# Where the FFN's bias is added: TensorE's accumulator or GpSimd on the residual

## The edit

The bias is no longer a product of TensorE. It is loaded in full precision to all 128 partitions (FB, 128x256), and GpSimd adds it to the residual XR in place, once for each half of a block, after ScalarE has normalised that half. The add of half 0 stands behind the clip in slot 14, that of half 1 between the two tap adds of slot 1, two blocks later. VectorE's last add of a half waits for it. The split of the bias and its three small transfers go.

```diff
-        FBP = sb("FBP", [3, D], BF16)
+        FB = sb("FB", [P, D])
...
+        n_pool = Steps(sem("n_pool"), "bias0 bias1", lead=1)
...
-            sync.dma_start(FB, f_b.rearrange("(a n) -> a n", a=1)).then_inc(ld_o, 16)
+            sync.dma_start(FB[:, :], f_b.rearrange("(a n) -> a n", a=1).broadcast_to([P, D])).then_inc(ld_o, 16)
...
             def c_out(b, i):
+                dve.wait_ge(n_pool.sem, n_pool.after(f"bias{i}", b))
                 dve.wait_ge(c_pe.sem, c_pe.after(f"ffn{i}", b))
                 v_.tensor_tensor(XR[i], psG, XR[i], ALU.add).then_inc(c_dve.sem, 1)
...
-                    if v == 3 and not c:
-                        bias_parts()
...
+            def c_bias(b, i):
+
+                if b == 0 and i == 0:
+                    pool.wait_ge(ld_o, N_O * 16)
+                pool.wait_ge(n_act.sem, n_act.after(f"norm{i}", b))
+                x = XR[i].rearrange("p (s d) -> p s d", s=2)
+                g_.tensor_tensor(x, x, FB[:, :].unsqueeze(1).broadcast_to([P, 2, D]), ALU.add
+                                 ).then_inc(n_pool.sem, 1)
...
+                    if v == 1 and tail:
+                        c_bias(b - 2, 1)
                     if v == 14 and c:
                         q_scale(b - 1, 0)
                         q_clip(b - 1, 0)
+                        c_bias(b - 1, 0)
...
             q_clip(NBLK - 2, 1)
             q_times(NBLK - 2, 1)
+            c_bias(NBLK - 2, 1)
...
             for i in range(2):
+                c_bias(NBLK - 1, i)
                 q_scale(NBLK - 1, i)
                 q_clip(NBLK - 1, i)
                 q_times(NBLK - 1, i)
...
                 for s in range(2):
                     dst = psG[:, s * D:(s + 1) * D]
-                    mm(dst, ONESB[:, :], FBP[:, :], start=True, stop=False)
                     for k in range(KT):
                         for part in range(3):
-                            x = mm(dst, XQT[:, s * KT + k, :], WQT[:, k, part, :], start=False,
+                            x = mm(dst, XQT[:, s * KT + k, :], WQT[:, k, part, :], start=k == 0 and part == 0,
                                    stop=k == KT - 1 and part == 2)
```

More of the change, by code:

```diff
@@ L90, in build @@
         IDB = sb("IDB", [P, P], BF16)
-        ONESB = sb("ONESB", [3, P], BF16)
         SELH = sb("SELH", [P, P])
@@ L163, in build @@
         FS = sb("FS", [P, 3, 2 * NQB + 1])
-        FB = GZ[1][0:1, 0, 0:D]
-        FBS = sb("FBS", [1, 3, D], BF16)
-        FBR = GZ[1][0:1, 1, :].rearrange("p (a d) -> p a d", a=2)
         ps = [ctx.enter_context(nc.psum_tensor(f"ps{i}", [P, 2, 512], F32)) for i in range(4)]
@@ L177, in build @@
         psGb = psG.bitcast(BF16)[:, 0:512]
-        ld_const, ld_fb, ld_rc = sem("ld_const"), sem("ld_fb"), sem("ld_rc")
+        ld_const, ld_rc = sem("ld_const"), sem("ld_rc")
         ld_sel, ld_o, ld_f = sem("ld_sel"), sem("ld_o"), sem("ld_f")
@@ L197, in build @@
                                     "p1 r1 p2 r2 p3")
-        r_dve = Steps(sem("r_dve"), "b1 s1 b2 s2 b3")
         o_act = Steps(sem("o_act"), "tanh down up")
@@ L233, in build @@
         blk = ctx.enter_context(nc.Block())
-        N_CONST, N_SEL, N_O, N_CX, N_CW = 6, 2 * NSUB, 3, 4, 4
+        N_CONST, N_SEL, N_O, N_CX, N_CW = 5, 2 * NSUB, 3, 4, 4
         N_RC = 8
@@ L386, in body @@
                         store_c(b - 2, 1)
[L387 to L390, removed]
                     if v >= 2 and FRONT[v - 2] not in ("X", "Z"):
@@ L664, in o_parts @@
                 o_then(v_.tensor_copy(WQT[:, :, 2, :], r), "p3")
[L666 to L676, removed]
             def body(b, p, a=True, c=True, tail=True, ln=True):
@@ L821, in _ @@
             g_.memset(POW[:], -0.5).then_inc(zeroed, 1)
-            for steps in (a_pool, h_pool, c_pool, q_pool, r_pool):
+            for steps in (a_pool, h_pool, c_pool, q_pool, n_pool, r_pool):
                 pool.sem_inc(steps.sem, steps.turns(0))
@@ L1065, in _ @@
             act.dma_start(IDB[:, :], constb[:, 0:P]).then_inc(ld_const, 16)
-            act.dma_start(ONESB[:, :], constb[0:3, 640:768]).then_inc(ld_const, 16)
             act.wait_ge(ld_f, 32)
@@ L1607, in first @@
                     if v == 17 and c:
-                        if not tail:
-                            pe.wait_ge(ld_fb, 48)
                         c_linear(b - 1, 0)
```

## The computation

```python
x = L0_attn_u                                           # (2, 4096, 256) float32
x = x + _L0_attn_ref(_layernorm(x), ...)                # state-space layer: projections, conv, scan
x = x + _L0_ffn_ref(_layernorm(x), weight, bias, delta_w, delta_act)

def _L0_ffn_ref(x, weight, bias, delta_w, delta_act):
    x_q = mxfp4_pseudo_quant(x, delta_act)              # blocks of 32, four-bit values and a scale
    w_q = mxfp4_pseudo_quant(weight, delta_w.reshape(-1, 1))
    return jnp.einsum('bsd,od->bso', x_q, w_q) + bias
```

## Baseline

| what | value |
|---|---|
| time, median of 3 (lowest to highest) | 1868.48 us (1864.9 to 1870.42) |
| the profiled execution's own time | 1866.58 us |
| span of the profiled execution | 1864.8 us |
| PE busy | 1654.1 us (89%) |
| DVE busy | 1383.8 us (74%) |
| ACT busy | 1335.8 us (72%) |
| POOL busy | 1210.9 us (65%) |
| chain that ended last | PE 43%, DVE 20%, ACT 17%, POOL 10%, issue 6% |

### Profiler output for the unedited kernel

The page is one execution under the profiler, slowest core; times in us unless marked ns, Lnnn a source line. Parts: engine busy times, 40 slices in busy tenths (PEclk is TensorE's granted clock), DMA queues, the critical chain, the costliest instruction groups (busy, mean ns, idle before and its releaser), DMA issues.

```text
span 1864.8 us, 83282 instructions
## 1 busy us (share of the span) xinstructions
PE 1654.1 (89%) x36194; PEld 1348.9 (72%) x36194; DVE 1383.8 (74%) x2623; ACT 1335.8 (72%) x2398; POOL 1210.9 (65%) x1208
## 2 busy tenths in 40 slices
PE   3888999999899999989999998999999999999963
PEld 2676877777777777777778777777877777787741
DVE  4676878787787878778787877878787777878652
ACT  5866787776778777677877777777777777777640
POOL 2454676757667675867767586776758677675743
PEclk8898999999999999999999999999999999999985
DMA  6010202121020212202021210202121020212111
GB/s 159 22 25 13 82 19 82 29 70 40 22 80 25 82 29 55 56 23 82 23 82 28 64 47 22 82 23 83 28 74 39 21 82 23 71 28 72 27 36 47
DMA packets 174052, 92.98 MB, mean 50 GB/s; under 512 B 78585, under 2 KB 169466, under 8 KB 173690
## 3 DMA queue, kind: packets, MB, share of 16 engines
q1 hardware_dynamic: 172420, 87.28, 16.8%
q10 hardware_dynamic: 1270, 0.38, 0.1%
HBM read 51.43 MB, written 36.18 MB: 47 GB/s over the span
## 4 chain that ended last, share of the span: by engine, by line
PE 43%; DVE 20%; ACT 17%; POOL 10%; issue 6%; SPq 2%; DMA 2%; ACTq 0%; POOLq 0%; DVEq 0%
PE ps L1411 23%; DVE TAP L517 5%; PE ps L1466 5%; ACT TAP L1108 5%; PE ps L1394 4%; PE ps L1443 3%; DVE CC L514 3%; PE ps L1454 3%; ACT BB L1100 3%; PE ps L1481 3%; POOL BB L830 2%; POOL CC L830 2%; DVE BB L514 2%; ACT CC L1100 2%; DVE MM L539 2%
## 5 line engine op out<-in xcount | busy, mean ns | idle before, releaser
L1411 PE MATMUL ps<-UT,WALL 128*128 128x260 f16 x6912 | 871.5, 276 | 52.1 <-DVE TAP L517 50.3
L1411 PEld LDWEIGHTS ps<-UT,WALL 128*128 128x128 f16 x6912 | 651.3, 98 | 178.7 <-DVE TAP L517 62.6
L830 POOL TENSOR_TENSOR BB<-BB,TAP 128x512 f32<-128x512 f32 x256 | 326.8, 1277 | 330.4 <-DVE TAP L517 326.5
L830 POOL TENSOR_TENSOR CC<-CC,TAP 128x512 f32<-128x512 f32 x256 | 326.2, 1274 | 141.1 <-DVE TAP L517 139.5
L517 DVE SCALAR_TENSOR_TENSOR TAP<-ps,PAR,TAP 128x512 f32<-128x512 f32 x544 | 403.8, 742 | 0.0
L1100 ACT ACTIVATE BB<-ps,PAR 128x512 f32<-128x512 f32 x256 | 199.5, 779 | 249.1 <-PE ps L1411 247.3
L1108 ACT ACTIVATE TAP<-ps,PAR 128x512 f32<-128x512 f32 x544 | 372.7, 685 | 2.8 <-POOL CC L830 2.8
L514 DVE SCALAR_TENSOR_TENSOR CC<-ps,PAR,CC 128x512 f32<-128x512 f32 x256 | 191.9, 750 | 183.9 <-ACT TAP L1108 182.9
L514 DVE SCALAR_TENSOR_TENSOR BB<-ps,PAR,BB 128x512 f32<-128x512 f32 x256 | 191.8, 749 | 152.2 <-ACT TAP L1108 148.0
L1100 ACT ACTIVATE CC<-ps,PAR 128x512 f32<-128x512 f32 x256 | 200.5, 783 | 95.3 <-PE ps L1411 94.2
L1466 PEld LDWEIGHTS ps<-CC,BB 64*64 64x64 f32 x8192 | 145.4, 134 | 96.1 <-issue 96.0
(11 more groups left out here) (155 smaller groups left out, 2144.7 us busy)
## 6 DMA issues: line engine op xcount, KB each, us to landing
yo_d<-YSB SPq DMA_DIRECT2D x256, 64.0 KB
LNU<-in_L_attn_u SPq DMA_DIRECT2D x16, 512.0 KB, 4.9
yd_d<-YSB SPq DMA_DIRECT2D x256, 32.0 KB
EU<-ecs_d SPq DMA_DIRECT2D x32, 256.0 KB
YDO<-yo_d SPq DMA_DIRECT2D x128, 64.0 KB
YDO<-yd_d SPq DMA_DIRECT2D x32, 256.0 KB
EU<-in_L_attn_u SPq DMA_DIRECT2D x16, 512.0 KB
out<-XRB SPq DMA_DIRECT2D x32, 256.0 KB, 2.2
```

Source lines behind the costliest of these rows:

```text
L830: g_.tensor_tensor(dst, dst, TAP[tile][:, :], ALU.add).then_inc(f_pool.sem, 1)
L1411: i = mm(dst, w[:, k, wp, :], utp[:, k, up, cols], start=n == 0, stop=n == KT * len(PARTS) - 1, skip_group_check=quadrant)
```

## Forecast, written ahead of the run

The chain was taken to move between engines: TensorE in slot 7, ScalarE then VectorE around slots 14 to 17. Sum: 1868.5 - 5.9 + 7 - 0.4, about 1869 us, range 1859 to 1880.

## Timing with the edit

Change in run time: +0.43%.

The changed kernel takes 1874.19 us (median of 7; 1872.63 to 1875.93) against 1868.24 us before: ratio 1.0043, 95% interval 1.0025 to 1.0062. It is slower by 0.4%, which is little but clear of the noise.

What follows compares the result with a forecast made beforehand.

Steps and rivals of the forecast that it cites:

- The products removed: Slot 7: two bias products per half leave TensorE's chain, 0.42 us a block, 5.9 us over some 14 blocks; slot 17 nothing.
- GpSimd's added 41 us: 32 GpSimd adds of about 1.28 us fit a 3.96 us gap (half 0) and a wait for VectorE (half 1).
- The add holds VectorE: After the clip, half 0's add holds VectorE's rounding, and the tap sum TensorE waits for, some 1.2 us.
- The delayed projection: TensorE's projection starts near 923.95, releasing ScalarE at about 925.55 instead of 925.05: about 0.5 us, 7 us over 14 blocks.
- The strongest way to slower: Rounding's delay passes whole through GpSimd's slots 15 to 17: 1.2 us times 14 less 5.9, 1879 us; slower given 0.30.
- Start and end cancel: Setup saves about 1 us of splitting; the end pays 1.28 us for an add, saves about 0.7 us on last products.

## Looking back

### Why the prediction was near but forecast no change

The main cause: in slot 14 of a block's 18 slots the bias add on GpSimd starts just as VectorE begins to round, holds the first rounding step (the mask) for 1.1 us, and so lengthens a wait of TensorE from 1.64 to 2.74 us, after which TensorE's clock falls to 1.2 GHz in 13 of 14 blocks. With the same adds on GpSimd and the first one started after the rounding, the kernel took 1855.1 us, ratio 0.9956 to before; as changed it took 1874.2 us, ratio 1.0043.

- *The products removed give 0.42 us a block in slot 7, nothing in slot 17.* Right in place, a little small: 0.52 us a block by the trace, 7.3 us over 14 blocks. With the two products put back on TensorE, slot 7 returned to its old length.
- *GpSimd's added 41 us are nearly free.* Right: 40 us more of busy time, and once the first add of a block stands after the rounding, nothing is lost in slots 14 to 16.
- *The add holds VectorE by some 1.2 us.* Right: the mask took 1.52 us instead of 0.42, and the tap sum behind it came 1.11 us late. The Trainium skill, "SBUF — State Buffer", section "Who interferes with whom", has VectorE, in its modes that use two ports, contend with GpSimd for one shared port pair, which whoever issues first keeps for the whole instruction. The trace agrees in its times, though it doesn't show the mode: the mask started 0.03 us after the add and ended 0.28 us after the add's end.
- *The delayed projection would cost about 0.5 us of the chain.* This is the step that failed, as a size. The wait did release ScalarE 0.55 us later, as forecast (926.48 us against 925.05, in a block that starts 0.88 us later), but the step took every duration behind that as it was before. In the one block where the clock stayed full the cost was 0.47 us, and with filler products in TensorE's wait it was 0.46 us in all 14. In the other 13 blocks as changed it was 1.4 to 1.75 us, since the next projection took 2.40 us instead of 1.50. The excess over 0.47 us sums to 13.6 us; the filler made the kernel 13.9 us faster (1860.3 us).
- *The strongest way to slower was 1.2 us passing whole through GpSimd's packed slots.* Its loss, 1.2 us in 14 blocks or 16.8 us, came near the 20.1 us of slots 15 to 17 by luck, since the way was another: with the clock kept, slot 16 returned 0.64 us of the 1.1.
- *Start and end cancel.* Nearly: the start gained 2.0 us rather than 1, in every one of the changed kernels (the five splitting steps had taken VectorE from 91.47 to 93.43 us); at the end the add stands on the chain for 1.22 us and the last products are 0.75 us shorter.

By these terms, -7.3 + 6.6 (0.47 us in 14 blocks) + 13.6 - 2.0 + 0.5 gives 11 us, where the medians differ by 6 and the profiled spans by 7.5. The rest pulls both ways. In three blocks, in slots 0 to 6, the trace of before is 0.8 to 1.5 us slower than that of after: in two of them TensorE falls to 1.2 GHz there (from 428.5 and 1513.9 us), in the third it waits 1.87 us for a DMA (at 749.6 us). In one block the trace of after has both and loses 2.2 us (at 639 us). Some 1.7 us more are gained at each end, whose cause stays open. So it is partly luck that a forecast without the 13.6 us came within 5 us: its own terms also came out 3 us too slow, and the rest, 4 to 5 us, has nothing to do with them.

### What to carry to other kernels

Work moved to an idle GpSimd isn't free by its length: look which VectorE operations run beside it. Those between SBUF tiles can be held for the whole instruction, and a start 2.4 us later in the same gap can turn a loss into a gain (1.0043 to 0.9956 here). And when a change lengthens a wait of TensorE, price the products behind the wait at both clocks.

### What the runs showed of the hardware

- Not only the one-source mask is held. A VectorE step with two float32 tiles in SBUF took 1.65 us instead of 0.69 beside a GpSimd add, and the add, started 0.05 us after another such step, took 1.78 us instead of 1.27. A step of the same operation with one operand in a bank of sums kept 0.75 us.
- In slot 16 TensorE stayed at 2.4 GHz behind waits of 1.64 and 1.31 us in all 14 blocks, and fell to 1.2 GHz behind waits of 2.74 us in 13. The wait's length alone doesn't settle it: with zero products put back in slot 7 the same wait of 2.74 us brought the fall in 7 of 14 blocks, with the add moved behind two of the four rounding steps a wait of 2.59 us brought it in 11, and in slots 0 to 6 of the kernel before it came behind two waits of 1.75 us (ended at 427.1 and 1512.3 us) but not behind others as long. What picks the blocks is not shown. The Trainium skill, "TensorE: Matmul & The Clock Gate", section "HAM oscillation — how this bites in real kernels", describes waits that send TensorE back to its lower clock, so that the work after each starts slow. The trace agrees on the fall, but in the block shown the work started at nearly full pace: the first twelve products behind the wait took 1.61 us, the clock fell in their course, and the next twelve took 2.40 us, against 1.49 us when the wait was filled.
- Twelve products whose result nothing reads, set into TensorE's wait, made the changed kernel 13.9 us faster by the medians (1874.2 to 1860.3 us).
